# A graph loop whose roots and norms move from VectorE to GpSimd and ScalarE

**Profile.** The page is one execution under the profiler, slowest core; times in us unless marked ns, Lnnn a source line. Parts: engine busy times, 40 slices in busy tenths (PEclk is TensorE's granted clock), DMA queues, the critical chain, the costliest instruction groups (busy, mean ns, idle before and its releaser), DMA issues. The chain is left out here.

```text
span 1099.2 us, 15947 instructions
## 1 busy us (share of the span) xinstructions
PE 766.0 (70%) x4636; PEld 628.1 (57%) x4636; DVE 896.2 (82%) x3028; ACT 418.9 (38%) x1036; POOL 580.9 (53%) x529
## 2 busy tenths in 40 slices
PE   0103888889998977969999999999996303444323
PEld 0102677767777766857888888888884202131123
DVE  7998998977888878999799940588887688988388
ACT  1008777763333334534555555100001212426223
POOL 2000000007777760067777777888888777787400
PEclk9999888889999987989999999755555555566656
DMA  7000111112222112122222220000000112334401
GB/s 247 4 15 15 39 47 31 47 40 51 60 59 52 32 9 27 58 66 48 87 67 71 83 66 9 8 7 7 6 7 8 42 14 58 104 111 135 111 20 39
DMA packets 72794, 55.14 MB, mean 50 GB/s; under 512 B 32534, under 2 KB 65433, under 8 KB 72732
## 3 DMA queue, kind: packets, MB, share of 16 engines
q1 hardware_dynamic: 56204, 48.72, 14.1%
q0 software_dynamic: 16384, 5.54, 6.0%
q10 hardware_dynamic: 144, 0.20, 0.0%
HBM read 36.65 MB, written 17.76 MB: 49 GB/s over the span
## 5 line engine op out<-in xcount | busy, mean ns | idle before, releaser
L564 POOL DMA_INDIRECT sb_arena<-table,sb_arena x384 | 445.9, 1161 | 171.0 <-issue 116.8
L548 POOL DMA_INDIRECT sb_late<-lists,sb_window_at x128 | 128.0, 1000 | 279.7 <-DMA lists<-sb_arena 238.0
L744 PE MATMUL ps_four<-sb_late 128*128 128x64 bf16 x1064 | 137.6, 301 | 3.6 <-DVE sb_late L1398 0.8
L1396 DVE TENSOR_TENSOR sb_late<-sb_far_lo,sb_iota_lo 128x1792 bf16<-128x1792 bf16 x76 | 83.0, 1092 | 69.2 <-PE ps_four L744 66.8
L744 PEld LDWEIGHTS ps_four<-sb_late 128*128 128x128 bf16 x1064 | 122.6, 143 | 18.4 <-DVE sb_late L1398 16.3
L717 PE MATMUL ps_four<-sb_we,sb_arena 128*128 128x128 f32 x1024 | 131.3, 281 | 0.0
L717 PEld LDWEIGHTS ps_four<-sb_we,sb_arena 128*128 128x128 f32 x1024 | 119.1, 191 | 14.5 <-issue 14.5
L709 PE MATMUL ps_H<-sb_x2nT,sb_we 128*128 (+1 forms) x512 | 125.2, 390 | 1.6 <-DVE sb_be_parts L1177 1.6
L932 ACT ACTIVATE sb_arena<-ps_H,sb_be_c 128x256 f32<-128x256 f32 x256 | 107.3, 471 | 31.0 <-PE ps_H L709 29.3
L709 PEld LDWEIGHTS ps_H<-sb_x2nT,sb_we 128*128 128x128 f32 x512 | 95.7, 197 | 13.0 <-DVE sb_be_parts L1177 1.8
L864 ACT ACTIVATE sb_arena<-sb_arena,sb_owner_mid 128x368 f32<-128x368 f32 x128 | 76.6, 598 | 52.5 <-DVE sb_arena L1140 49.6
(11 more groups left out here) (278 smaller groups left out, 1391.2 us busy)
## 6 DMA issues: line engine op xcount, KB each, us to landing
outputs<-sb_arena SPq DMA_DIRECT2D x24, 512.0 KB, 2.7
sb_arena<-outputs SPq DMA_DIRECT2D x12, 1024.0 KB, 6.7
sb_arena<-in_adj SPq DMA_DIRECT2D x32, 256.0 KB, 2.9
sb_arena<-table,sb_arena POOLq DMA_INDIRECT x384, 2.8
sb_x2nT<-in_L_ffn_edge_index SPq DMA_DIRECT2D x8, 512.0 KB, 7.5
sb_xs<-in_x SPq DMA_DIRECT2D x32, 128.0 KB, 2.5
out_x<-sb_xs SPq DMA_DIRECT2D x12, 256.0 KB, 2.6
sb_late<-lists,sb_window_at POOLq DMA_INDIRECT x128
```

The costliest lines, as they stand in the source:

```text
L548: pool.indirect_dma_start(bk.bitcast(i32)[:, p * WINDOW:(p + 1) * WINDOW], None, lists, bass.IndirectOffsetOnAxis(ap=window_at[:, p:p + 1] ...
L564: pool.indirect_dma_start(rows[:, g, c, o, :], None, table[0:M, :], bass.IndirectOffsetOnAxis(ap=idxT[:, at:at + 1], axis=0), bounds_check ...
L744: last = nc.tensor.matmul(ps_F, hot_lo[k][:, :, c], hot_hi[k][:, :, c], start=(first and c == 0), stop=(end and c == FB - 1))
L1396: V.tensor_tensor(hot_lo[k], far_lo[:, bass.ds(b * FB, FB)].unsqueeze(1).to_broadcast([P, P, FB]), iota_lo[:, :, :], ALU.is_equal)
```

**Starting point.**

| what | value |
|---|---|
| time, median of 3 runs (lowest to highest) | 1101.53 us (1099.83 to 1101.56) |
| the profiled execution's own time | 1100.97 us |
| its span in the trace | 1099.2 us |
| busy in the span: PE, DVE, ACT, POOL | 766.0, 896.2, 418.9, 580.9 us |
| 96 to 246 us (150 us): busy PE, DVE, ACT, POOL; granted clock | 123.78, 134.62, 114.12, 0.19 us; 0.86 |
| 246 to 405 us (159 us): the same | 140.43, 132.66, 54.63, 119.72 us; 0.98 |
| 470 to 1048 us (578 us): the same | 424.44, 442.75, 189.51, 445.64 us; 0.72 |

**Computes.**

```python
# 32 graphs of 256 nodes, 128 features; H = 512
x = x + gnn(layernorm(x), adj)
x = x + ffn(layernorm(x))
...
def gnn(x, adjacency, epsilon, W1, b1, rms_weight, W2, b2):
    agg = epsilon * x + einsum('bnm,bmd->bnd', adjacency, x)
    h = einsum('bnd,dh->bnh', agg, W1) + b1
    h = silu(h * rsqrt(mean(h * h) + 1e-6) * rms_weight)
    return einsum('bnh,hd->bnd', h, W2) + b2
...
def ffn(x, ...):   # graph attention over 524288 edges, then 4 experts
    h = x_flat @ W_gat
    # per edge: softmax weights over each destination, sum of messages,
    # layer norm of 16 values, the best two of four experts are mixed
```

**Modification.** GpSimd computes the six roots of steps -1 to 13 as one power with exponent -0.5, and with them the tiles `xn` and `x2n` of both layer norms. From step 14 on VectorE takes the roots by its Newton chain as before and one product (`centre`, minus mean times root), and ScalarE makes `xn` and `x2n` with it. The roots of the two layer norms now lie side by side in `root`, and the RMS norm's are columns 4 and 5. On TensorE the transposes of `x2n` move to the start of the next step, the table's product behind `ps_Y`, the root's broadcast ahead of the second products, and the products that make the window offsets to the first half of step 14. The copy of the table's rows out of PSUM moves from VectorE to ScalarE, and VectorE adds the residual behind the multiplications by the root instead of ahead of them. The store of the lists and the offsets on ScalarE move to the start of step 14. The tiles' constants (`nhalf` set to -0.5, `mvs` to 1.0 at the start) are left out below.

```diff
-        mv = sb("mv", [P, 2, 2, 2])
+        mvs = sb("mvs", [P, 2, 2, 2, 2])
+        centre = sb("centre", [P, 2, 2])
...
+        POOLED = COUNT_STEPS
...
+            def normalise(i, p):
+
+                q = 1 - p
+                pool.wait_ge(s["ms_ready"], i + 3)
+                some(pool, s["rb_in_psum"], i - 2)
+                some(pool, s["xn_ready"], i + 1)
+                some(pool, s["x2n_ready"], i - 4)
+                nc.gpsimd.tensor_tensor(root[:, :], var[:, :], nhalf[:, :], ALU.pow).then_inc(s["root_ready"], 1)
+                pool.wait_ge(s["root_ready"], i + 2)
+                some(pool, s["aggT_in_psum"], i)
+                for u in range(2):
+                    last = nc.gpsimd.tensor_scalar(xn[:, q, u, :], xs[:, 2 * (i + 1) + u, :], mvs[:, q, 0, u, 0:1], root[:, u:u + 1],
+                                                   ALU.subtract, ALU.mult)
+                last.then_inc(s["xn_ready"], 1)
+                if on(i, 4):
+                    some(pool, s["x2nT_in_psum"], i - 5)
+                    for u in range(2):
+                        last = nc.gpsimd.tensor_scalar(x2n[:, p, u, :], xs[:, 2 * (i - 4) + u, :], mvs[:, q, 1, u, 0:1], root[:, 2 + u:3 + u],
+                                                       ALU.subtract, ALU.mult)
+                    last.then_inc(s["x2n_ready"], 1)
+
+            for i in range(FIRST + 1, POOLED):
+                normalise(i, i % 2)
...
-                if isinstance(i, int) and i == COUNT_STEPS + 1:
-                    pe.wait_ge(s["windows_ready"], 1)
                 if on(i, 5):
-                    pe.wait_ge(s["x2nT_ready"], i - 4)
-                    pe.wait_ge(s["wcat_ready"], 2)
-                    some(pe, s["tb_ready"], i - 5)
-                    some(pe, s["x1_ready"], i - 3)
+                    pe.wait_ge(s["x2n_ready"], i - 4)
+                    some(pe, s["x2nT_ready"], i - 5)
+                    some(pe, s["rb_ready"], i - 2)
                     for u in range(2):
-                        last = nc.tensor.matmul(ps_B[:, u * ROW:(u + 1) * ROW],
-                                                x2nTc[:, q, u * P:(u + 1) * P], wcat[:, :], start=True, stop=True)
-                    last.then_inc(s["tb_in_psum"], 1)
+                        last = nc.tensor.transpose(ps_X[:, u * P:(u + 1) * P], x2n[:, q, u, :], ident[:, :])
+                    last.then_inc(s["x2nT_in_psum"], 1)
...
+                if isinstance(i, int) and i == COUNT_STEPS:
+                    pe.wait_ge(s["above_counted"], P)
+                    pe.wait_ge(s["x1_ready"], i - 3)
+                    pe.wait_ge(s["tb_ready"], i - 5)
+                    nc.tensor.matmul(windows_bank, above[:, :], ident[:, :], start=True, stop=False)
+                    nc.tensor.matmul(windows_bank, ones[0:1, :], list_base[:, :], start=False, stop=True).then_inc(s["above_in_psum"], 1)
...
+                if on(i, 5):
+                    if i == COUNT_STEPS:
+                        pe.wait_ge(s["windows_ready"], 1)
+                    pe.wait_ge(s["x2nT_ready"], i - 4)
+                    pe.wait_ge(s["wcat_ready"], 2)
+                    some(pe, s["tb_ready"], i - 5)
+                    some(pe, s["x1_ready"], i - 3)
+                    for u in range(2):
+                        last = nc.tensor.matmul(ps_B[:, u * ROW:(u + 1) * ROW],
+                                                x2nTc[:, q, u * P:(u + 1) * P], wcat[:, :], start=True, stop=True)
+                    last.then_inc(s["tb_in_psum"], 1)
+                if on(i, 2):
+
+                    pe.wait_ge(s["root_ready"], i + 2)
+                    some(pe, s["x2nT_ready"], i - 4)
+                    some(pe, s["rb_ready"], i - 2)
+                    for u in range(2):
+                        last = nc.tensor.matmul(ps_R[:, u * P:(u + 1) * P], root[:, 4 + u:5 + u].to_broadcast([P, P]),
+                                                ident[:, :], start=True, stop=True)
+                    last.then_inc(s["rb_in_psum"], 1)
...
-                if on(i, 2):
-
-                    pe.wait_ge(s["root_ready"], i + 2)
-                    some(pe, s["x2nT_ready"], i - 4)
-                    some(pe, s["rb_ready"], i - 2)
-                    for u in range(2):
-                        last = nc.tensor.matmul(ps_R[:, u * P:(u + 1) * P], root[:, 2 + u:3 + u].to_broadcast([P, P]),
-                                                ident[:, :], start=True, stop=True)
-                    last.then_inc(s["rb_in_psum"], 1)
-                if on(i, 4):
-                    pe.wait_ge(s["x2n_ready"], i - 3)
-                    some(pe, s["x2nT_ready"], i - 4)
-                    for u in range(2):
-                        last = nc.tensor.transpose(ps_X[:, u * P:(u + 1) * P], x2n[:, p, u, :], ident[:, :])
-                    last.then_inc(s["x2nT_in_psum"], 1)
...
-                if isinstance(i, int) and i == COUNT_STEPS:
-                    pe.wait_ge(s["above_counted"], P)
-                    pe.wait_ge(s["x1_ready"], i - 2)
-                    pe.wait_ge(s["tb_ready"], i - 4)
-                    nc.tensor.matmul(windows_bank, above[:, :], ident[:, :], start=True, stop=False)
-                    nc.tensor.matmul(windows_bank, ones[0:1, :], list_base[:, :], start=False, stop=True).then_inc(s["above_in_psum"], 1)
...
+                if i == COUNT_STEPS:
+                    act.wait_ge(s["sent_ready"], 1)
+                    act.wait_ge(s["list_pad"], 1)
+                    act.dma_start(lists.rearrange("(p c) one -> p (c one)", p=P), sent.bitcast(i32)).then_inc(s["lists_stored"], 16)
+                if on(i, 5):
+                    act.wait_ge(s["x2nT_in_psum"], i - 4)
+                    some(act, s["tb_in_psum"], i - 6)
+                    nc.scalar.activation(x2nTc[:, q, :], ps_X, ACT.Identity)
+                    nc.scalar.activation(x2nT[:, bass.ds((i - 5) * NODES, NODES)], ps_X,
+                                         ACT.Identity).then_inc(s["x2nT_ready"], 1)
+                if i == COUNT_STEPS:
+                    act.wait_ge(s["above_in_psum"], 1)
+                    nc.scalar.activation(window_at[:, :], windows_bank, ACT.Identity, scale=0.5).then_inc(s["windows_ready"], 1)
...
+                if on(i, 5):
+                    act.wait_ge(s["tb_in_psum"], i - 4)
+                    some(act, tb_stored[q], 16 * half(i - 5, q), None)
+                    nc.scalar.activation(tb[:, q, :, :].rearrange("p u c -> p (u c)"), ps_B, ACT.Identity).then_inc(s["tb_ready"], 1)
...
-                    some(act, s["x2nT_in_psum"], i - 3)
+                    some(act, s["x2nT_in_psum"], i - 4)
                     some(act, s["u_ready"], i - 2)
                     nc.scalar.activation(rb[:, :], ps_R, ACT.Identity).then_inc(s["rb_ready"], 1)
+                if on(i, -1) and i >= POOLED:
+                    act.wait_ge(s["centre_ready"], i - POOLED + 1)
+                    some(act, s["aggT_in_psum"], i)
+                    for u in range(2):
+                        last = nc.scalar.activation(xn[:, q, u, :], xs[:, 2 * (i + 1) + u, :], ACT.Identity,
+                                                    bias=centre[:, 0, u:u + 1], scale=root[:, u:u + 1])
+                    last.then_inc(s["xn_ready"], 1)
+                if on(i, 4) and i >= POOLED:
+                    act.wait_ge(s["centre_ready"], i - POOLED + 1)
+                    some(act, s["x2nT_in_psum"], i - 5)
+                    for u in range(2):
+                        last = nc.scalar.activation(x2n[:, p, u, :], xs[:, 2 * (i - 4) + u, :], ACT.Identity,
+                                                    bias=centre[:, 1, u:u + 1], scale=root[:, 2 + u:3 + u])
+                    last.then_inc(s["x2n_ready"], 1)
                 some_counts(1)
-                if on(i, 4):
-                    act.wait_ge(s["x2nT_in_psum"], i - 3)
-                    some(act, s["tb_in_psum"], i - 5)
-                    nc.scalar.activation(x2nTc[:, p, :], ps_X, ACT.Identity)
-                    nc.scalar.activation(x2nT[:, bass.ds((i - 4) * NODES, NODES)], ps_X,
-                                         ACT.Identity).then_inc(s["x2nT_ready"], 1)
...
-                if isinstance(i, int) and i == COUNT_STEPS:
-                    act.wait_ge(s["sent_ready"], 1)
-                    act.wait_ge(s["list_pad"], 1)
-                    act.dma_start(lists.rearrange("(p c) one -> p (c one)", p=P), sent.bitcast(i32)).then_inc(s["lists_stored"], 16)
-                    act.wait_ge(s["above_in_psum"], 1)
-                    nc.scalar.activation(window_at[:, :], windows_bank, ACT.Identity, scale=0.5).then_inc(s["windows_ready"], 1)
...
+                if i <= POOLED:
+                    some(dve, s["root_ready"], i + 1)
                 if on(i, -1):
-                    if peeled:
-                        dve.wait_ge(s["ln1_mv"], i + 2)
-                    last = V.tensor_scalar(var[:, 0:2], mv[:, q, :, 1], LN_EPS, None, ALU.add)
```

(71 more changed lines are left out.)

**Effect.** Faster: a run takes 1.8% less time than it did.

The changed kernel takes 1081.13 us (median; 1080.15 to 1083.67), the kernel before took 1100.68 us in the runs beside it: a ratio of 0.9823, 95% interval 0.9806 to 0.9840, or 19.5 us less. That is 2 us above the predicted 1079 us.

A forecast was written before the change was run, and what follows sets the result against it. The window transfers were taken to bound the gain at about 22 us (12 from counting steps, some 6 from offsets, some 5 already spare), the loop allowing 24 to 25; 1101.5 less 22 gave 1079 us, range 1067 to 1091.

The forecast's parts named there:

- The late steps: Graph loop after the counting steps: a step falls from 8.43 to an estimated 7.7 us, 14 us over 19 steps.
- The second cause: Late steps: the norms leave VectorE, about 1 us a step, helping bring a step to 7.7 us.
- the cycle: Late steps: root, ScalarE's copy, VectorE's four multiplications, next first product; the copy waits for TensorE, the multiplications for the copy.
- The counting steps: 14 graph-loop steps while ScalarE counts keys: 10.65 us falls to an estimated 9.7 us, a gain of 12 us.
- 9 us of TensorE's work: Counting steps: TensorE needs about 9 us a step at its granted clock.
- VectorE's Newton time: Counting steps: VectorE loses the Newton chain, about 2 us a step.
- The offsets: Window start: offsets no longer end a step, so windows begin some 6 us earlier, besides the 12 us from counting steps.
- The gate: Where VectorE takes up the windows: window transfers allow a gain of about 22 us, the loop 24 to 25.
- the loop's lead over the windows: Before the change, window transfers already end some 5 us before VectorE takes them up at 423.27 us.
- The way to a slower kernel: Counting steps: GpSimd's work exceeds 11 us a step or delays VectorE that much; kernel near 1115 us; slower, chance 0.06.

**Why the prediction was nearly right in its sum, and wrong in a term.**

**The main cause.** Two things end last before VectorE can take up the windows: the 128 window transfers, 170 us from their first issue, and the loop's last table rows. Before, the loop ended last, at 423.2 us, 7.7 us after the last window was issued. The change moved both. GpSimd's power and norms let the counting steps end sooner, so that the windows start sooner: with the roots taken back by VectorE and the norms given to ScalarE throughout, the first window came 10.4 us later and the kernel took 1091.54 us, 10.4 us more (4.3 of them in step 0, where ScalarE's norms then stand behind its counts). And the root's broadcast ahead of the second products on TensorE lets the loop keep up with the windows: with that block alone put back, a late step took 9.39 us for 7.74, the loop ended 32 us behind the last window, and the kernel took 1130.53 us. The last window's issue ended at 401.88 for 415.51 us, and the end of the loop was no longer the last wait: together they make up the 19.4 us by which VectorE took up the windows earlier (403.90 for 423.27 us). The kernel went from 1100.68 to 1081.13 us.

**The late steps: right in size, wrong in one cause.** The prediction put a late step at 7.7 us, by the earlier root on TensorE and by the norms leaving VectorE. It measured 7.74 us for 8.45. The second cause was none: with the four norms back on VectorE (1.0 us a step) a step took 7.76 us and the kernel 1081.10 us. They lie mostly in the 0.61 us in which VectorE waits for ScalarE's copy of the root, and in the 0.16 us of the product that they replace. Before, TensorE waited 0.6 us a step for VectorE's multiplications, as the prediction said of the cycle, and 0.2 us for ScalarE's copy of the transposes. Now it waits for the root alone, 0.4 us a step with and without the norms on VectorE, and in each of 16 steps of the changed kernel VectorE's addition of the residual starts 0.04 us behind the end of the second products. So the closing ring has become root, broadcast, second products, addition, next root, and the norms are not in it. The prediction had TensorE's and VectorE's own work, 7.4 us each, as the bound: TensorE is busy 7.3 us a step, VectorE 6.5. The gain was counted over 19 steps; the 15 whole ones from 16 to 30 gave 10.6 us. The loop's end moved by 21.7 us, not 24 to 25.

**The counting steps: the term that was mis-sized.** It was taken as 12 us, for 14 steps that go from 10.65 to 9.7 us (which makes 13). It measured 5.0 us. The new step was well placed (9.33 us steady, 9.51 on average); the old one was not, as 10.65 us was read from one pair of rows, while the 14 steps averaged 9.87 us and seven of them took less than 10. That pair ran at a granted clock of 0.84; before the change steps at 0.97 and 0.98 took 9.98 and 9.97 us. After it steps at 1.00 took 9.33 us and steps at 0.83 took 10.1, so near full clock a step lost 0.6 us, not 1. The prediction's 9 us of TensorE's work holds at the low clock (9.1 us busy before); at 1.00 it is 7.9. VectorE's Newton time went where it could not be used: 21.1 us of waits for the product ahead of the sorting, in 13 steps, where there had been 0.2 us. ScalarE is the nearest bound in a step at full clock: one more count of 0.72 us on it lengthened such a step by 0.64 us and the kernel by 5.3 us, but three steps at a clock of 0.82 to 0.88 by nothing. VectorE is next: with the norms back on it (1.05 us) a step at full clock took 0.75 us more and the kernel 3.5 us more, as VectorE then waited 0.7 us a step for GpSimd's power.

**The way in, which the sum left out.** Step 0 begins 2.3 us earlier, as the first roots no longer pass through a Newton chain of VectorE ahead of it; with that chain back it began at 94.36 us, for 92.52 after the change and 94.80 before.

**The offsets: right size, but their own worth is not pinned down.** The prediction gave 6 us to their new place. From the start of step 14 to the first window it is 5.8 us for 12.8, so 7.0. But with the offsets put back it was 10.1 us, so their place alone is worth 4.3 of the 7.0; step 14 ran at a granted clock of 1.00 there and of 0.86 before the change. The first window came only 2.9 us later, as step 14 began 1.5 us earlier in that trace, and the kernel took 1.7 us more, which is about the spread between runs. Their early place makes TensorE wait 2.4 us, and step 14 take 14.48 us for 9.30, but that delays the loop alone and costs no time while the windows are the last wait.

**The gate: right.** The prediction said that the windows would allow about 22 us and the loop a little more. They allowed 19.4, and the loop 21.7: VectorE's last wait is for the windows in the trace after, 2.4 us behind the table's store. The 1.8 us won between there and the gathers were not foreseen. So a sum of 12 and 6 stood for 2.3, 5.0 and 7.0 at the first window; the loop's lead over the windows, taken as some 5 us, was 5.8. That the total came within 2 us is in part luck: a term that was 7 us too large met four that were left out or too small (by 2.3, 1.0, 0.8 and 1.8 us).

**The way to a slower kernel** that the prediction named needed GpSimd's power and norms to take over 11 us a step or to hold VectorE up. They take 1.35 + 4 x 0.79 = 4.5 us. VectorE was not held up: its key maxima take 540 ns each beside GpSimd's work and 541 ns in the run without it, its normalising statistics 286 and 293 ns.

The Trainium skill, "SBUF — State Buffer", section "SBUF: two separate sides", says that GpSimd can block a VectorE instruction only where that instruction runs in a two-port mode, or reads two inputs from SBUF while GpSimd's reads SBUF too. The key maxima and the statistics read one, so the trace agrees. The Trainium skill, "Perfetto Trace Analysis", section "GPSIMD Engine Instruction", advises timing GpSimd by the distance of starts and not by the printed span. In a counting step of the trace after, the power starts at 149.82 us and the first norm at 151.26, 1.44 us for a printed 1.34; the pairs of norms start 1.56 us apart for a printed 1.57. So the rows are good to a tenth here.

**What stays open.** Of the moves on TensorE only the root's was put back alone, and within the new order; the root moved alone in the kernel before, the later transposes of `x2n`, the table's copy on ScalarE and the later addition of the residual were not run, so how they share the 0.7 us of a late step is not shown. That the sorting, put ahead of `form`, would use VectorE's new wait was not tried. Step 3 takes 13.07 us after the change, at a granted clock of 0.76, and 9.68 before, at 0.94, while step 7 took 12.32 before, at 0.74; why the clock fell in one step and not in the other is not shown, nor whether the change raised its mean over the counting steps from 0.86 to 0.92.

**What to carry to other kernels.**

Where two chains run to one meeting point, price both, and read which of them is the releaser there; had only the windows moved here, nothing would have been gained by these rows, as VectorE waited for the loop's table rows, stored 7.7 us behind the last window's issue. In an in-order ring of engines the place of a small block (a broadcast of 0.6 us) can matter more than work taken off the fullest engine: misplaced in the new order it cost 49 us, while four norms in the late steps cost nothing. The 49 us are no measure of what the move gained, 0.7 us a late step: in that run ScalarE's norms also stand behind the late root, and TensorE waits for them. And take a step's length over all steps of a stage, and beside its granted clock, not from one pair of rows: 10.65 us, at 0.84, stood for an average of 9.87.

**What the runs showed of the hardware.**

TensorE's granted clock can fall right after a wait of a few microseconds, and the same wait did not bring it down each time. The stretches of the trace after and of the run with late offsets, both from 225 to 235 us (length, then busy time and instructions of PE, PEld, DVE, ACT and POOL, granted clock, DMA share, GB/s):

```profile
225.00:235.00 10.00, 7.55 (x27) 5.78 (x25) 4.36 (x26) 5.46 (x18) 2.88 (x3) 0.72 0.07 21
```

```profile
225.00:235.00 10.00, 8.33 (x53) 7.01 (x53) 7.13 (x36) 7.89 (x24) 0.63 (x1) 1.00 0.22 64
```

The first has the wait of 2.44 us for the counts, in which TensorE was idle from 226.6 to 229.1 us. Its clock stood at 1.00 until the end of this wait and then fell; from 230 to 239 us it was 0.50, its level of 1.2 GHz, though TensorE was busy throughout, and from 240 us it was back at 1.00, which is 2.4 GHz. The 16 instructions of the second products took 3.78 us at the low level, where they took 2.05 us with the offsets put back. So 1.7 of the 5.2 us by which step 14 is longer are the low clock in this product alone. The same wait (2.45 us) in the run with the late norms back on VectorE was followed by the low level too, but only from 229 to 231 us in full, and the second products took 2.05 us again. With the root's broadcast put back the wait of 2.45 us was there too, and step 14 ran at 1.00 from end to end. In the runs other than the changed kernel that have early offsets step 14 took 11.8 to 15.0 us.
